# First cross attention: context sums on GpSimd, three value copies on ScalarE, the third pair's scores ahead of the first turns

### What does this kernel compute?

```python
def _L0_xattn_ref(query, key_value, Wq, bq, Wk, bk, Wv, bv, Wo, bo):
    scale = D ** (-0.5)
    q = (query @ Wq + bq).reshape(B, Nq, H, D).transpose(0, 2, 1, 3)
    k = (key_value @ Wk + bk).reshape(B, Nkv, H, D).transpose(0, 2, 1, 3)
    v = (key_value @ Wv + bv).reshape(B, Nkv, H, D).transpose(0, 2, 1, 3)
    attn = jnp.einsum('bhqd,bhkd->bhqk', q, k) * scale
    attn = jnp.clip(attn, -CLAMP, CLAMP)
    attn = jax.nn.softmax(attn, axis=-1)
    attn = jnp.where(jnp.any(jnp.isnan(attn)), jnp.asarray(1.0 / Nkv, attn.dtype), attn)
    x = jnp.einsum('bhqk,bhkd->bqhd', attn, v).reshape(B, Nq, Cq)
    return x @ Wo + bo
...
    x = x + _L0_xattn_ref(_layernorm(x, axis=-1), ctx_768, L0_xattn_Wq, L0_xattn_bq, ...)
    x = x + _L0_attn_ref(...)      # and ten more sublayers
```

### What does the change do?

GpSimd sums the context by halving, two batches at a time, in 9 additions for each pair of batches, into the tile that ScalarE used as its scratch; ScalarE's four sums go. ScalarE copies the values of batches 0, 1 and 2 out of PSUM, each behind a turned copy of the same turn of its loop; VectorE keeps those of batch 3. TensorE writes the scores of the third pair ahead of the first pair's turns instead of behind them.

```diff
@@ semaphores
-        ctx_summed = sem("ctx_summed")
+        halved = sem("halved")
@@ GpSimd
             rstd(1)
-            pool.wait_ge(ctx_summed, B)
+            pool.wait_ge(load["ctxT_first"], 16)
+            pool.wait_ge(load["ctxT_rest"], 16)
+            h = Steps(pool, halved)
+            part = act_a[0:CA, :].rearrange("p (b k) -> p b k", b=2)
+            for pair in range(2):
+                whole = ctxT[:, 2 * pair * SK:2 * (pair + 1) * SK].rearrange("p (b k) -> p b k", b=2)
+                h.done(pool.tensor_tensor(part, whole[:, :, 0:SK // 2], whole[:, :, SK // 2:SK], ALU.add))
+                m = SK // 4
+                while m > 1:
+                    h.done(pool.tensor_tensor(part[:, :, 0:m], part[:, :, 0:m], part[:, :, m:2 * m], ALU.add))
+                    m //= 2
+                h.done(pool.tensor_tensor(ctx_sum[0:CA, 2 * pair:2 * pair + 2].unsqueeze(2), part[:, :, 0:1], part[:, :, 1:2], ALU.add))
             n.done(pool.tensor_scalar(ctx_mean[0:CA, :].rearrange("p (b q) -> p b q", b=B),
@@ ScalarE, context_attention
-                def sum_context(b):
-
-                    if b:
-                        act.wait_ge(ctx_summed, b)
-                    act.activation(act_a[0:CA, 0:SK], ctxT[:, b * SK:(b + 1) * SK], ACT.Copy,
-                                   accum_out=ctx_sum[0:CA, b:b + 1]).then_inc(ctx_summed, 1)
-
@@
                             if p == 0:
-                                act.wait_ge(load["ctxT_first"], 16)
-                                act.wait_ge(pool_set, SET_T)
-                                sum_context(0)
                                 context_keys(0, *L0_KEYS[-1][0])
-                                act.wait_ge(load["ctxT_rest"], 16)
-                                sum_context(1)
-                                sum_context(2)
                                 context_keys(0, *L0_KEYS[0][0])
@@
                     if layer == 0 and p < 2:
                         context_keys(0, *L0_KEYS[p][-1])
-                    if layer == 0 and p == 2:
-                        sum_context(3)
+                    if layer == 0 and p in (2, 3, 5):
+                        b, bank = L0_VALUES[p - 1]
+                        act.wait_ge(v_in_psum, b + 1)
+                        act.copy(big_c[:, b * SK:(b + 1) * SK], banks[bank][:, :]).then_inc(v_ready, 1)
@@ TensorE, context_attention
+                    if layer == 0 and p == 1:
+                        scores(2)
                     if 1 <= p <= PAIRS:
                         turn_probs(2 * p - 2)
                         turn_probs(2 * p - 1)
-                    if 1 <= p < PAIRS - 1:
+                    if 1 + (layer == 0) <= p < PAIRS - 1:
                         scores(p + 1)
@@ VectorE, context_attention
-                    if layer == 0 and p in (2, 3, 5, 7):
+                    if layer == 0 and p == 7:
                         b, bank = L0_VALUES[p - 1]
                         v.wait_ge(v_in_psum, b + 1)
                         v.tensor_copy(big_c[:, b * SK:(b + 1) * SK], banks[bank][:, :]).then_inc(v_ready, 1)
```

### What does the profiler show before the change?

One profiled execution on the slowest core, in us unless ns is written; L12 is line 12 of the kernel. 1 busy time (PEld: TensorE's weight loads), 2 busy tenths in 40 slices (PEclk: granted clock), 3 DMA queues, 4 the chain that ended last, 5 costly groups with the idle time before them and its releaser, 6 DMA issues.

```text
span 274.9 us, 5592 instructions
## 1 busy us (share of the span) xinstructions
PE 253.3 (92%) x2167; PEld 200.7 (73%) x2167; DVE 176.5 (64%) x477; ACT 123.3 (45%) x318; POOL 47.9 (17%) x52
## 2 busy tenths in 40 slices
PE   8899998788999999999799999998899899988996
PEld 7366676568755787788577867887898477877996
DVE  1889975846489856768588684423477342544874
ACT  3899861446777644542165455324221134411320
POOL 4003100000019100000600670040000268000000
PEclk9999999999999999999999999999999999999999
DMA  6699999100000000000740000083000600000000
GB/s 177 167 422 429 411 427 427 56 2 0 2 0 0 5 2 0 2 0 2 268 193 0 0 2 1 0 305 155 2 1 0 271 2 0 0 2 0 2 1 10
DMA packets 4046, 25.76 MB, mean 94 GB/s; under 512 B 498, under 2 KB 1138, under 8 KB 2356
## 3 DMA queue, kind: packets, MB, share of 16 engines
q1 hardware_dynamic: 4020, 25.41, 23.7%
HBM read 25.34 MB, written 0.07 MB: 92 GB/s over the span
## 4 chain that ended last, share of the span: by engine, by line
PE 67%; DVE 13%; ACT 10%; issue 5%; DMA 2%; POOL 1%; SPq 1%; POOLq 0%; DVEq 0%; ACTq 0%
PE psum L1047 10%; PE psum L1060 7%; PE psum L952 5%; PE psum L975 5%; PE psum L811 5%; PE psum L826 4%; PE psum L966 2%; PE psum L1275 2%; PE psum L839 2%; PE psum L765 2%; DMA ctxT<-in_ctxT 2%; ACT probs L558 2%; PE psum L1194 2%; PE psum L776 2%; PE psum L941 1%
## 5 line engine op out<-in xcount | busy, mean ns | idle before, releaser
L417 POOL TENSOR_TENSOR nw<-nw,minus_half 128x1 f32<-128x1 f32 x13 | 7.2, 553 | 132.4 <-DVE nw L1367 102.3
L626 ACT ACTIVATE probsT<-psum 128x256 f32<-128x256 f32 (+2 forms) x24 | 11.8, 490 | 29.1 <-PE psum L1047 29.1
L1638 DVE SCALAR_TENSOR_TENSOR act_a<-probsT,psum 128x256 f32<-128x256 f32 (+2 forms) x24 | 13.3, 553 | 13.5 <-ACT probsT L626 13.3
L1047 PE MATMUL psum<-xnT,f_w 128*128 128x128 f32 x160 | 20.3, 277 | 0.2 <-DVE big_a L1647 0.2
L765 PE MATMUL psum<-early 128*128 128x128 f32 x146 | 19.6, 274 | 0.0
L1060 PE MATMUL psum<-f_w,big_a 128*128 128x128 f32 x128 | 18.0, 279 | 1.7 <-DVE x L1655 1.5
L826 PE MATMUL psum<-early,probs 128*128 128x128 f32 x128 | 18.4, 278 | 1.2 <-ACT probs L558 0.7
L1047 PEld LDWEIGHTS psum<-xnT,f_w 128*128 128x128 f32 x160 | 18.9, 192 | 0.4 <-DVE big_a L1647 0.4
L594 ACT ACTIVATE probs<-psum,negmax 128x512 f32<-128x512 f32 x16 | 11.0, 688 | 17.7 <-DVE negmax L1504 16.4
L826 PEld LDWEIGHTS psum<-early,probs 128*128 128x128 f32 x128 | 14.1, 141 | 6.3 <-ACT probs L558 4.0
L765 PEld LDWEIGHTS psum<-early 128*128 128x128 f32 x146 | 16.5, 142 | 2.2 <-issue 2.0
(11 more groups left out here) (374 smaller groups left out, 574.0 us busy)
## 6 DMA issues: line engine op xcount, KB each, us to landing
f_w<-in_f_w SPq DMA_DIRECT2D x3, 1024.0 KB, 17.9
late<-in_late SPq DMA_DIRECT2D x1, 2952.5 KB, 13.1
f_w<-in_f_w SPq DMA_DIRECT2D x1, 2048.0 KB, 21.9
f_w<-in_f_wg SPq DMA_DIRECT2D x1, 2048.0 KB, 7.5
f_w<-in_f_wd SPq DMA_DIRECT2D x2, 1024.0 KB, 9.2
f_wg<-in_f_wg SPq DMA_DIRECT2D x1, 1536.0 KB, 27.5
f_wu<-in_f_wu SPq DMA_DIRECT2D x1, 1536.0 KB, 27.0
f_wd<-in_f_wd SPq DMA_DIRECT2D x1, 1536.0 KB, 28.5
```

Source lines behind the costliest of these rows:

```text
L626: act.activation(tg[:, e % 2, 0:C], banks[e % 2][:, 0:C], ACT.Tanh, scale=0.5).then_inc(tanh_ready, 1)
L1047: ins = pe.matmul(bank[:, c * T:(c + 1) * T], wt(e, c), xnT[:, :], start=True, stop=True)
L1638: gated_at[e] = st.count(v.scalar_tensor_tensor(out=act_a[:, 0:C], in0=tg[:, e % 2, 0:C], scalar=1.0, in1=banks[e % 2][:, 0:C], op0=ALU.ad ...
```

### How fast was the old version?

| | before |
|---|---|
| time, median of 3 runs | 278.2 us (276.55 to 278.93) |
| profiled execution, its time / its span | 276.64 us / 274.9 us |
| TensorE matmul busy | 253.3 us (92%) |
| VectorE busy | 176.5 us (64%) |
| ScalarE busy | 123.3 us (45%) |
| GpSimd busy | 47.9 us (17%) |
| granted TensorE clock | 1.0 of full speed |
| chain of waits, whole span | PE 67%, DVE 13%, ACT 10%, issue 5%, DMA 2% |

### What was predicted before the run?

TensorE's queue was taken to set the pace in the first cross attention, ScalarE close behind. 278.2 us plus 1.5 for the late second inverse, less something for unseen slack, gave 279.4 us; range 277.2 to 281.0.

### Faster or slower?

New time over old: 1.0074, so slower.

| | before | after |
|---|---|---|
| time, median of 12 runs each | 277.24 us (276.21 to 278.93) | 279.02 us (278.65 to 282.3) |
| ratio after / before | | 1.0074, 95% interval 1.0048 to 1.0101 |
| span of the profiled execution | 274.9 us | 276.9 us |
| busy: TensorE / VectorE / ScalarE / GpSimd | 253.3 / 176.5 / 123.3 / 47.9 us | 253.3 / 175.0 / 121.8 / 55.5 us |

The change made the kernel slower by some 2 us (0.0074 of 277 us; the interval is 1.3 to 2.8).

The account below looks back on a forecast made before the run.

Parts of the forecast that it names:

- Some 0.75 us won up to 21 us: First cross attention: third pair's scores start near 11.9 us instead of 13.67, using TensorE's idle time; some 0.75 us won.
- The fifth pair's turns 0.4 us later, and the second inverse 1.5 us later than now: TensorE's inverse turns wait for late value copies on ScalarE: fifth pair's turns 0.4 us later, second inverse 1.5 us later.
- slack that it couldn't place: Unspecified deduction from 278.2 + 1.5 us for slack not seen, giving 279.4 us.
- GpSimd's halving takes an estimated 10 us, to about 19 us, before the first inverse is wanted: GpSimd's context sums: 18 adds, estimated 10 us, from 8.7 to about 19 us, before the first inverse is wanted.
- VectorE's relief has no chain to shorten: First cross attention: taking three value copies off VectorE shortens no chain.
- The other side: Strongest opposite case: value copies end before TensorE comes to the inverse, early 0.75 to 1 us kept, 277.3 us.

### Why was the prediction right?

**The result.** The prediction was 279.4 us, 1.2 us above its 278.2; measured were 279.02 us against 277.24, 0.48 to 1.01% slower. That the two times agree within 0.4 us is in part luck: the 278.2 was the median of three executions and lies 1 us above that of twelve, and the measured rise, some 2.05 us, is larger than the 1.2 forecast. The main cause is the one that it named. The change moved the value copies of batches 1 and 2 from VectorE to ScalarE, behind a turned copy each. TensorE's turn of the inverse denominators waits for them, because it writes the same PSUM bank, and it stands ahead of the next turns and scores in TensorE's queue. In the profile after, TensorE idles 1.18 us before each of the first two inverses, both times until the value copy ends. Counted from the second pair's scores to the new `x`, the attention sublayer takes 34.18 us after and 32.92 before. With the copies back on VectorE and the rest of the change kept, the sublayer was 2.06 us shorter than with the change and 0.80 us shorter than before. With the copies left on ScalarE and the inverse put into another bank, it was 1.8 to 2.1 us shorter than with the change, by the first or the second pair's scores (that run spoils two batches' sums and is read for time alone). Both ratios to the kernel before have an upper end below 1.003; the change's, 1.0074, has a lower end of 1.0048.

**Some 0.75 us won up to 21 us.** Right, slightly too much. Counted from the second pair's scores, the fifth pair's came 0.65 us earlier. By the parts alone, the early scores shorten the sublayer by 0.67 us and the sums on GpSimd by 0.35 us; both, with the copies on VectorE, by 0.80.

**The fifth pair's turns 0.4 us later, and the second inverse 1.5 us later than now.** Right. Counted the same way, the first inverse, right ahead of these turns, came 0.60 us later than before and the second 1.49 us. The scores behind the first are then 0.24 us late, the last ones 1.28 us, and the sublayer ends 1.26 us late. The prediction had carried 1.5 us to the end and taken 0.3 us off for slack that it couldn't place; so its 1.2 us fits the sublayer, not the whole.

**GpSimd's halving takes an estimated 10 us, to about 19 us, before the first inverse is wanted.** Right: with the sums alone added it ran from 8.5 to 17.6 us, and TensorE turned the first inverse at 23.22 us without waiting for GpSimd.

**VectorE's relief has no chain to shorten.** Right: its wait for scores rose from 1.2 to 4.3 us within the sublayer, as its copies went.

**What the sum lacked.** The sublayer accounts for 1.26 us of the 2.05 that the ratio gives (its interval is 1.3 to 2.8). The profile of the change has 0.61 us more ahead of the first scores. That isn't shown to belong to the change: the first scores came anywhere from 7.20 to 8.60 us over eight programs with the same warm-up of 24 matmuls, which alone took 4.4 to 5.5 us. In the kernels before and after these matmuls took 421 ns each at the median, those of the same size right behind them 273 ns. The Trainium skill, TensorE: Matmul & The Clock Gate, Part 1, says that the moment at which the full clock comes varies from run to run of one kernel; the durations here fit that, though the clock column reads 1.00 throughout the start and doesn't show it.

Falls of the clock aren't needed for the loss. Four executions of the change have a mean granted clock of 1.000, with spans of 276.9 to 277.2 us; twelve such of the kernel before have 274.5 to 275.3. That is some 2.3 us, so about 1 us beside the sublayer's 1.26, and what it is stays open, the start being the likeliest place. Of the other executions of the change seven have 0.994 and spans of 277.1 to 277.9 us, and one 0.982 and 280.5; where their clock fell isn't known, and in the profiles of four variants of the change it fell far behind this sublayer, near 230 us. With the value copies moved and nothing else, a fall is seen at the inverses: TensorE idled 1.80 and 1.18 us before them, its granted clock fell to 0.50 (1.2 GHz) behind both waits, and the same turns, fills and scores took 4.1 instead of 2.5 us each time. With the whole change but the scores late it fell behind one of two waits of 1.18 us. The profile of the change kept 1.00 behind its two.

**The other side.** For the case that the copies end before TensorE comes to the inverse the prediction gave 277.3 us. They didn't: the first ended at 24.1 us, after TensorE had stood idle at the inverse for 1.18 us.

### What carries over to other kernels?

Before moving a copy out of PSUM to an engine with time to spare, look at what waits for the bank that it frees, and where that waiter stands in its queue: a copy of 0.6 us that comes 1.2 us late held a 0.3 us transpose, and behind it the whole of TensorE, which was the pace setter. Place the copy by when its bank is wanted, not by the mean load of the engine; ScalarE was at 45% and still the wrong place at that moment. And a wait of a TensorE that is else busy can cost more than its length: behind three of the six such waits seen here its clock fell, for 1.6 us more each.

### What did the runs show of the hardware?

- A wait of TensorE of 1.2 to 1.8 us in a stretch where it was otherwise nearly always busy was followed by a granted clock of 0.50 in three of six such waits before the inverses (both with the value copies alone, one of two with the scores late, neither with the change). Each fall cost 1.6 us, about as much as the wait or more. A fall came without such a wait too: near 228 us the clock read 0.50 in four of eight profiles, where from 205 us on no wait of TensorE had been over 0.45 us, and the same matmuls took some 1.0 us longer than in the kernel before.
- On GpSimd the seven halvings of 97 x 256 down to 97 x 4 took 2.87 us together against 1.27 us for the one addition into 97 x 512 ahead of them: the seven small steps cost more than twice the large one, though together they write fewer elements (508 on each partition).
